# Attention with split and whole key tiles: the whole tiles spread over the pairs and heads

**Profiler page.** How to read it: one execution, slowest core, us unless ns; L and a number is a source line. 1 busy time by engine, 2 the same in 40 slices (tenths; PEclk the granted TensorE clock), 3 DMA queues, 4 the chain that set the end, 5 groups by cost and what they waited for, 6 DMA issues and landing times.

```text
span 472.9 us, 12554 instructions; the slowest of 8 cores (469.9 to 472.9 us)
## 1 busy us (share of the span) xinstructions
PE 436.6 (92%) x5339; PEld 320.8 (68%) x5339; DVE 400.4 (85%) x691; ACT 314.2 (66%) x390; POOL 348.8 (74%) x293
## 2 busy tenths in 40 slices
PE   5998999999999989999988998988986999999995
PEld 2554777677776856776766786757853877787884
DVE  1455889999998989898999899999988899988744
ACT  2326768886755958766958664755677687878680
POOL 1334778899898799889899789888673566655793
PEclk9899999999999999999999999999998999999998
DMA  7897600643001020411310101000010000000013
GB/s 169 170 151 135 91 2 1 117 65 47 1 2 47 1 46 3 92 24 46 44 26 3 46 3 46 1 1 26 23 46 2 0 1 1 2 0 1 1 46 134
DMA packets 17271, 19.67 MB, mean 42 GB/s; under 512 B 1344, under 2 KB 15680, under 8 KB 17216
## 3 DMA queue, kind: packets, MB, share of 16 engines
q0 software_dynamic: 7488, 8.39, 12.1%
q1 hardware_dynamic: 9184, 9.97, 7.5%
q10 hardware_dynamic: 544, 0.52, 0.4%
HBM read 23.07 MB, written 2.10 MB: 53 GB/s over the span
## 4 chain that ended last, share of the span: by engine, by line
PE 56%; DVE 22%; POOL 8%; ACT 7%; issue 5%; DMA 1%; POOLq 0%; SPq 0%; DVEq 0%
PE S L1430 9%; PE R L1461 9%; DVE probs L957 9%; PE S L1382 6%; POOL prest L541 5%; PE S L1579 5%; PE S L1578 5%; PE S L1580 5%; PE R L1382 5%; PE R L1457 3%; ACT probs L709 3%; PE R L1566 3%; PE R L1458 2%; PE R L1459 2%; DVE R L986 2%
## 5 line engine op out<-in xcount | busy, mean ns | idle before, releaser
L541 POOL TENSOR_TENSOR prest<-probs 128x1024 f16<-128x1024 f32 x96 | 182.7, 1917 | 40.3 <-ACT probs L709 40.0
L709 ACT ACTIVATE probs<-probs,lift 128x1024 f32<-128x1024 f32 x128 | 145.5, 1148 | 80.0 <-DVE probs L957 79.7
L957 DVE SCALAR_TENSOR_TENSOR probs<-S,limit 128x1024 f32<-128x1024 f32 x128 | 151.2, 1213 | 2.1 <-PE S L1430 1.9
L1430 PE MATMUL S<-Q,K 64*128 64x512 f16 x768 | 96.4, 378 | 10.0 <-DVE probs L957 8.8
L1457 PE MATMUL R<-V,probs 128*128 128x65 f16 x768 | 100.7, 194 | 3.7 <-DVE osb L984 1.6
L1457 PEld LDWEIGHTS R<-V,probs 128*128 128x128 bf16 x768 | 83.6, 113 | 29.6 <-issue 18.5
L1458 PE MATMUL R<-V,probs 128*128 128x64 f16 x768 | 100.6, 194 | 0.0
L1459 PE MATMUL R<-V,prest 128*128 128x65 f16 x768 | 99.4, 192 | 0.0
L1461 PE MATMUL R<-V,probs 128*128 128x65 f32 x512 | 89.7, 288 | 0.0
L1461 PEld LDWEIGHTS R<-V,probs 128*128 128x128 f32 x512 | 76.7, 190 | 0.0
L1459 PEld LDWEIGHTS R<-V,prest 128*128 128x128 f16 x768 | 72.4, 99 | 0.0
(11 more groups left out here) (207 smaller groups left out, 803.2 us busy)
## 6 DMA issues: line engine op xcount, KB each, us to landing
limit<-adj POOLq DMA_DIRECT2D x12, 512.0 KB, 11.3
xin<-x SPq DMA_DIRECT2D x4, 512.0 KB, 3.9
Q<-x1t SPq DMA_DIRECT2D x4, 512.0 KB, 2.9
probs<-x SPq DMA_DIRECT2D x2, 512.0 KB, 11.9
Q<-adj POOLq DMA_DIRECT2D x4, 256.0 KB, 4.0
out<-xTh SPq DMA_DIRECT2D x2, 512.0 KB, 3.2
xin<-x SPq DMA_DIRECT2D x2, 256.0 KB, 5.9
x1t<-x SPq DMA_DIRECT2D x1, 512.0 KB, 10.3
```

The source lines that it names most:

```text
L541: pool.tensor_tensor(prest[:, t % SLOTS, :, :], probs[:, t % SLOTS, :, :], pbf[:, t % SLOTS, :, :], ALU.subtract).then_inc(pool_rest_made, 1)
L709: act.activation(probs[:, t % SLOTS, :, :], probs[:, t % SLOTS, :, :], ACT.Exp, scale=1.0 / SC, bias=lift[:, 0:1]).then_inc(exped, 1)
L957: dve.scalar_tensor_tensor(probs[:, t % SLOTS, :, :], S[:, t % 2, :, :], -CLIP, limit[:, tile(t), blk(n)].unsqueeze(1).to_broadcast([P, 2, ...
L1430: last = pe.matmul(S[:, t % 2, e, :], lhsT=K[rows_e, kk, o, m * P:(m + 1) * P], rhs=Q[rows_e, n, qk * FT + o, :], start=(kk, qk) == passes ...
```

**Starting point.**

| | before |
|---|---|
| time, median of 3 | 474.9 us (474.22 to 475.58) |
| profiled execution: time, span of its slowest core | 474.67 us, 472.9 us |
| PE busy | 436.6 us (92%) |
| DVE busy | 400.4 us (85%) |
| POOL busy | 348.8 us (74%) |
| ACT busy | 314.2 us (66%) |
| chain of waits, share of the span | PE 56%, DVE 22%, POOL 8%, ACT 7% |

**Computes.**

```python
q, k, v = (heads(x @ W.T + b) for W, b in ((Wq, bq), (Wk, bk), (Wv, bv)))   # 4 heads of 64
scores = clip(q @ k.T / 8, -10, 10)
scores = where(adj == 0, -10, scores)
ctx = softmax(scores) @ v
out = layernorm(ctx @ Wo.T + bo + x) * gamma + beta
x = layernorm(x + out)
# second layer: h = x @ W; e = leaky_relu(s1 + s2) masked; x = layernorm(x + softmax(e) @ h)
```

**Patch.** In every pair of key tiles the even tile is split for both heads at hand, and the odd tile is split for one of them and whole for the other. `SPLIT_TILES`, `n_whole` and `rests` go. POOL's rest of an odd tile covers one head, 512 elements in a partition in place of 1024. V's split copy is laid out head by head (high part, then rest), so that a tile can hold split heads and whole heads beside each other, and the setup writes the two kinds of heads of an odd tile in two operations.

```diff
-    SPLIT_TILES = (0, 2, 3, 4, 6, 7, 8, 10, 11, 12, 13, 14)
...
-            "p (m two h d) -> p m two h d", m=MT, two=2, h=H)
+            "p (m h two d) -> p m h two d", m=MT, two=2, h=H)
...
+        def split_heads(m):
+            return slice(0, H) if m % 2 == 0 else slice(0, H, 2)
+        def split_subs(m):
+            return slice(0, 2) if m % 2 == 0 else slice(0, 1)
...
             def rest(t):
-                if tile(t) in SPLIT_TILES:
-                    pool.wait_ge(exped, t + 1)
-                    pool.tensor_tensor(prest[:, t % SLOTS, :, :], probs[:, t % SLOTS, :, :], pbf[:, t % SLOTS, :, :],
-                                       ALU.subtract).then_inc(pool_rest_made, 1)
+                subs = split_subs(tile(t))
+                pool.wait_ge(exped, t + 1)
+                pool.tensor_tensor(prest[:, t % SLOTS, subs, :], probs[:, t % SLOTS, subs, :], pbf[:, t % SLOTS, subs, :],
+                                   ALU.subtract).then_inc(pool_rest_made, 1)
...
             def split_v(n):
...
-                for t in tiles:
-                    last = pool.tensor_copy(Vp[:, n * NT + t, 0, :, 0:DH], src[:, t, :, :])
+                for t in range(NT):
+                    heads = split_heads(t)
+                    last = pool.tensor_copy(Vp[:, n * NT + t, heads, 0, 0:DH], src[:, t, heads, :])
...
             def v_value_in(n):
...
                 for t in range(NT):
-                    dst = (V[:, n * NT + t, :].rearrange("p (h d) -> p h d", h=H)[:, :, 0:DH] if t in whole else
-                           vstages[n][:, t, :].rearrange("p (h d) -> p h d", h=H))
-                    last = dve.scalar_tensor_tensor(
-                        dst, O[:, t // 2, (t % 2) * F:(t % 2 + 1) * F].rearrange("p (h d) -> p h d", h=H), 1.0 / WS,
-                        rows[:, 0, :].rearrange("p (h d) -> p h d", h=H), ALU.mult, ALU.add)
+                    src = O[:, t // 2, (t % 2) * F:(t % 2 + 1) * F].rearrange("p (h d) -> p h d", h=H)
+                    staged = vstages[n][:, t, :].rearrange("p (h d) -> p h d", h=H)
+                    heads = split_heads(t)
+                    last = dve.scalar_tensor_tensor(staged[:, heads, :], src[:, heads, :], 1.0 / WS, bias[:, heads, :],
+                                                    ALU.mult, ALU.add)
+                    if t % 2 == 1:
+                        whole = V[:, n * NT + t, :].rearrange("p (h d) -> p h d", h=H)
+                        last = dve.scalar_tensor_tensor(whole[:, 1:H:2, 0:DH], src[:, 1:H:2, :], 1.0 / WS, bias[:, 1:H:2, :],
+                                                        ALU.mult, ALU.add)
...
             def pv(v):
...
-                    pe.wait_ge(pool_rest_made, rests(made - 1))
+                    pe.wait_ge(pool_rest_made, made)
...
-                        if m in SPLIT_TILES:
+                        if m % 2 == 0 or e == 0:
                             hi, rest = pbf[:, slot, e, cols], prest[:, slot, e, cols]
-                            pe.matmul(o, lhsT=hi, rhs=Vp[:, m, 0, h, :], start=i == 0, stop=False)
-                            pe.matmul(o[:, 0:DH], lhsT=hi, rhs=Vp[:, m, 1, h, 0:DH], start=False, stop=False)
-                            last = pe.matmul(o, lhsT=rest, rhs=Vp[:, m, 0, h, :], start=False, stop=i == KT - 1)
+                            pe.matmul(o, lhsT=hi, rhs=Vp[:, m, h, 0, :], start=i == 0, stop=False)
+                            pe.matmul(o[:, 0:DH], lhsT=hi, rhs=Vp[:, m, h, 1, 0:DH], start=False, stop=False)
+                            last = pe.matmul(o, lhsT=rest, rhs=Vp[:, m, h, 0, :], start=False, stop=i == KT - 1)
```

More of the change, by code:

```diff
@@ L343, in half @@
             return slice(h * NT // 2, (h + 1) * NT // 2)
-        def n_whole(n):
-            return [t for t in range(NT) if n * NT + t not in SPLIT_TILES]
+        def split_heads(m):
+            return slice(0, H) if m % 2 == 0 else slice(0, H, 2)
+        def split_subs(m):
+            return slice(0, 2) if m % 2 == 0 else slice(0, 1)
         def tile(t):
@@ L367, in adds @@
             return p // CH * (CH // 2 - 1) + max(p % CH - 2, 0) // 2
-        def rests(t):
-            return sum(tile(x) in SPLIT_TILES for x in range(t + 1))
         def bcast(i):
@@ L609, in _ @@
             pool.wait_ge(v_ones, 1)
-            for m in SPLIT_TILES:
-                last = pool.memset(Vp[:, m, 0, :, DH], 1.0)
+            for m in range(MT):
+                last = pool.memset(Vp[:, m, split_heads(m), 0, DH], 1.0)
             last.then_inc(v_ones, 1)
@@ L617, in split_v @@
                 pool.wait_ge(v_made, g + 1 + AHEAD)
-                tiles = [t for t in range(NT) if t not in n_whole(n)]
                 src = vstages[n][:, :, :].rearrange("p t (h d) -> p t h d", h=H)
-                for t in tiles:
-                    last = pool.tensor_copy(Vp[:, n * NT + t, 0, :, 0:DH], src[:, t, :, :])
+                for t in range(NT):
+                    heads = split_heads(t)
+                    last = pool.tensor_copy(Vp[:, n * NT + t, heads, 0, 0:DH], src[:, t, heads, :])
                 last.then_inc(v_value, 1)
                 pool.wait_ge(v_value, g + 1)
-                for t in tiles:
-                    last = pool.tensor_tensor(Vp[:, n * NT + t, 1, :, 0:DH], src[:, t, :, :],
-                                              Vp[:, n * NT + t, 0, :, 0:DH], ALU.subtract)
+                for t in range(NT):
+                    heads = split_heads(t)
+                    last = pool.tensor_tensor(Vp[:, n * NT + t, heads, 1, 0:DH], src[:, t, heads, :],
+                                              Vp[:, n * NT + t, heads, 0, 0:DH], ALU.subtract)
                 last.then_inc(v_split, 1)
@@ L939, in v_value_in @@
                     dve.wait_ge(v_split, g + AHEAD)
-                whole = n_whole(n)
+                bias = rows[:, 0, :].rearrange("p (h d) -> p h d", h=H)
                 for t in range(NT):
-                    dst = (V[:, n * NT + t, :].rearrange("p (h d) -> p h d", h=H)[:, :, 0:DH] if t in whole else
-                           vstages[n][:, t, :].rearrange("p (h d) -> p h d", h=H))
-                    last = dve.scalar_tensor_tensor(
-                        dst, O[:, t // 2, (t % 2) * F:(t % 2 + 1) * F].rearrange("p (h d) -> p h d", h=H), 1.0 / WS,
-                        rows[:, 0, :].rearrange("p (h d) -> p h d", h=H), ALU.mult, ALU.add)
+                    src = O[:, t // 2, (t % 2) * F:(t % 2 + 1) * F].rearrange("p (h d) -> p h d", h=H)
+                    staged = vstages[n][:, t, :].rearrange("p (h d) -> p h d", h=H)
+                    heads = split_heads(t)
+                    last = dve.scalar_tensor_tensor(staged[:, heads, :], src[:, heads, :], 1.0 / WS, bias[:, heads, :],
[4 more added lines that the diff above has]
+                                                        ALU.mult, ALU.add)
                 last.then_inc(v_made, 1)
```

**Effect.** New time over old: 0.9847, so faster.

The changed kernel takes 467.65 us (median of 6, the kernel before 474.74 us beside it). The ratio is 0.9847, 95% interval 0.9834 to 0.986: 1.5% faster, 7.1 us by the medians.

What follows compares the result with a forecast made beforehand. No engine alone was taken as the limit in the first layer's attention; better order gives back idle time. 474.9 - 5 (idle) + 0.5 (setup) gives 470.4 us, 8 times in 10 between 465 and 477.5.

Steps and rivals of the forecast that it cites:

- TensorE is late in one pair and POOL in the next: First layer's attention: all-split pairs give TensorE 1.44 us of products, pairs with a whole tile 2.7 us; POOL's rhythm is opposite.
- TensorE's idle is 10 to 15 us: First layer's attention: TensorE's 6.3 us of idle in the 100 us read, scaled to some 240 us, is 10 to 15 us.
- It gives back 5 us: First layer's attention: the even rhythm returns 5 us of TensorE's idle; the remainder comes from DVE's normalisation work, which stays.
- An even rhythm from pair to pair: First layer's attention: every pair then asks about 2.1 us of TensorE, 1.92 plus a half rest of POOL; 5 us back.
- A half rest costs 1.0 us: POOL in the attention: 1.0 us expected for each half rest, 64 adding 2 to 3 us, for which POOL has idle time.
- The way to the other side: POOL in the attention: half rests cost 1.29 us, 64 add 21 us, about 480 us; slower by over 0.3% had 0.24.
- The setup costs 0.5 us: Setup: some more small operations on DVE and POOL, adding about 0.5 us.

**Why the prediction was right, and where it missed.**

The prediction was 470.4 us in a range of 465 to 477.5, faster; measured were 467.65 us against 474.74, a ratio of 0.9847. The main cause of the gain: in the attention, where TensorE and DVE hand their results to each other and both are nearly always busy, each waits less. From the first to the last clip, on one core, DVE's waits for TensorE and POOL fell from 17.6 to 8.2 us and TensorE's, most of them for DVE, from 12.1 to 4.7, with nearly the same work (DVE busy for 252.2 and 252.0 us of it, TensorE for 261.0 and 259.5), and the time fell by 9.0 us, from 273.2 to 264.2.

- *TensorE is late in one pair and POOL in the next, and spreading both evenly gives idle time back.* Both halves hold, each for about half. With TensorE's products spread and POOL's rests left in their old rhythm, the attention took 268.9 us on six of eight cores, 4.3 less; with POOL's rests spread and the products left as they were 269.3 us on five of eight, 3.9 less.
- *TensorE's idle is 10 to 15 us over the some 240 us of the attention.* The attention is 273 us long, and TensorE's waits in it were 12.1 us, inside the range. But that idle is one side of a pair: DVE waited 17.6 us, and the prediction did not price DVE's side.
- *It gives back 5 us; the rest is DVE's normalisation work, which stays.* This is the mis-sized term: 9.0 us came. TensorE's waits alone fell by 7.4 us, and 4.4 of the 4.7 that were left are for DVE. The products alone, at 4.3 us, are near the forecast. The other half is a part that it did not see: POOL's small normalisation steps stand in POOL's order behind two rests, and DVE waited 4.2 us for them. With just 6 of 96 rests left out, five of them right ahead of these steps, the attention took 268.5 us, 4.7 less, and no wait of DVE for POOL was left.
- *An even rhythm from pair to pair is what helps.* As a rule this failed. Whole tiles bunched in four successive pairs (1, 3, 5, 7) took 476.16 us, ratio 1.0011 (0.9998 to 1.0024), and not more. With strict alternation the time depends on which pair is the long one: 268.1 us of attention with tiles 1, 5, 9, 13 and 271.2 with 3, 7, 11, 15. DVE waited 4.0 us for the long products in the first, where they meet DVE's long turns, in which it has other work to do, and 10.5 us in the second, where they meet its short ones. Two other effects of the same exchange lie in these 3.1 us: 3.1 us less of waiting for POOL, and 2.5 us more in DVE's own instructions, 1.8 of them in multiplications that began while POOL was at a rest. The changed kernel asks for the same in every pair, and does not depend on such a placement.
- *A half rest costs 1.0 us, 2 to 3 us in all for POOL, which POOL can bear.* It took 1038 ns, 5.0 us in all over half the price of a whole rest, and POOL's idle bore it.
- *The way to the other side: a half rest costs 1.29 us, as an addition of 512 elements, 64 of them add 21 us, more than POOL's idle, and the time is 480 us.* The price did not come. The step behind it would not have followed from the rows either: 21 us over the 273 us are 7.8 us in 100, and POOL's idle in the 100 us read was 9.6.
- *The setup costs 0.5 us.* Nothing of it is seen, and so little could hardly be: the first clip starts at 46.5 us before and after (medians of the cores), but from core to core it varies by 3 us.

Of the 9.0 us, 7.3 show in the span of the slowest core. It is another core in each execution: after the change the part behind its last clip took 153.1 us at a mean granted clock of 0.985 over the span, before 151.6 us at 0.990. On cores with 0.999 that part is 151.2 and 150.7 us, so about 0.5 of these 1.5 us goes with the kernel; that the rest goes with the clock is a reading of single cores, not a test.

The Trainium skill, "TensorE: Matmul & The Clock Gate", in the row on queue depth of the table at its head, calls the queues of VectorE and GpSimd strictly first in, first out. The trace of the kernel before agrees: POOL's residual sum started at 239.12 us, right behind two rests of 4.26 us together, although DVE's multiplication, to whose result it adds, had ended at 235.54 us, and DVE stood still for 1.03 us until its first half was there.

**What to carry to other kernels.**

Measure a stage by itself, here from the first to the last clip, and list who waits for whom in it: DVE's waits fell by 9.4 us and TensorE's by 7.4 where the stage fell by 9.0. That the stage less one engine's waits is constant over several kernels does not make this engine the pacemaker; it was so for DVE, TensorE and ACT alike, as their work was the same. What decides is a run that takes one kind of wait away. Before evening out a load, look at what stands in an in-order queue ahead of something small that another engine needs: 6 rests left out at such places gave 4.7 us, as much as spreading all of TensorE's products (4.3). And a long step of one engine costs less where the engine that waits for it has a long turn of its own: 4.0 against 10.5 us of waiting, with no work saved.

**What the hardware showed beside that.**

A float32 product of 128 x 65 on 128 x 128 weights held TensorE for 0.25 us, against 0.03 us for one 16-bit product of the same shape. So for one query tile and head a whole key tile costs 0.25 us where the three products of a split one cost 0.09. The timeline of core 1 before shows it: the next product follows the float32 one (two records) after 0.25 us, the 16-bit ones follow one another after 0.02 to 0.04 us.

```profile
202.08 0.41 PE L1461 MATMUL R<-V,probs 128*128 128x65 f32 x2
202.33 0.19 PE L1457 MATMUL R<-V,probs 128*128 128x65 f16 x1
202.35 0.20 PE L1458 MATMUL R<-V,probs 128*128 128x64 f16 x1
202.39 0.19 PE L1459 MATMUL R<-V,prest 128*128 128x65 f16 x1
202.42 0.41 PE L1461 MATMUL R<-V,probs 128*128 128x65 f32 x2
```

POOL's rest takes 1893 ns for 1024 elements in a partition and 1039 for 512 (medians; the mean of the first, 1920, holds a few that ran beside DVE's multiplications and took up to 2692). That makes 1.67 ns an element and 0.19 us for the rest of the instruction; its addition of 512 float32 elements takes 1271 ns. The Trainium skill, "GPSIMD Engine Reference", section "3.1 Elementwise — side-by-side cycle accounting", states about 2.6 cycles an element for a two-input `tensor_tensor`; at the 1.2 GHz of that page it is an estimate of 2.17 ns. The float32 addition about agrees (with the same 185 ns for the rest of the instruction, (1271 - 185) / 512 = 2.12 ns); the rest, with one 16-bit input and a 16-bit output, is cheaper.
